# The head of a top-k search passed batch by batch, with the diagonal set in a copy and side work cut into the search's rounds

## The chip, the cores and the metric

The kernel runs on one core of a Trainium2 chip. Time is device microseconds of one execution. Before the change the median of 3 runs is 953.42 us (950.82 to 953.96). The profiled execution took 954.19 us, with a span of 952.5 us from its first instruction to its last.

## The reference, cut to what matters

Four layers work on `x` (4 batches of 256 tokens with 256 features). Each layer makes a conditioning and applies a feed-forward network to it. The change is in the first stage of the kernel, which computes the condition of layer 0 and prepares constants for the rest:

```python
adj = emb_s * emb_t                       # outer product of two rows, per batch
att = softmax(attention_weights, axis=-1) * (1.0 / sqrt(256))
adj = adj * att
adj = adj.at[:, diag, diag].set(-inf)
_, idx = top_k(adj.reshape(g, n * n), 2560)
out = zeros.at[rows, idx].set(1.0)        # 0/1 picture of the 2560 largest, per batch
```

`x = x + L0_ffn(out)` follows. Here `emb_s` is `side`, `emb_t` the row of `cond` and `attention_weights` is `x` itself. The same stage also splits the weights `W0` and `W1` of this network into a high and a low half-precision part; sums the absolute values of the two weights of layer 1 (for their ternary quantization); sums the squares of layer 2's slot matrix `mu` (for its norm); and makes layer 3's `softmax(expert_atom_weights) @ atoms * sigmoid(importance)`.

## The kernel before, in words

The first stage is `phase_topk`. It writes out the instruction list of each engine by hand; semaphores (`s_...`) are the only order between engines, so the order on an engine is the order of the code. Each batch is a picture of 256 x 256 values, held as 128 partitions x 512 values.

*Head.* The SP queue issues four transfers of `x` into `x_tok`, then `side` and `cond_rows`, the weights `w0` and `w1`, `idx`, `eaw`, `atoms`, `imp`, `mu_unit` and the two `bw`. DVE takes row maxima (L386), ACT the exponentials with their row sums (L276), POOL the outer product (L263), DVE the product of all (L394), when all exponentials are done. POOL then sets the diagonal of all batches in two instructions (L268, after all eight products). ACT makes the high part of each weight (L279), DVE the low part (L398), then DVE the indices and the small softmax of `eaw` (L401 to L415, with a transposition on PE, L317). PE transposes the pictures (L325) into PSUM and DVE copies each batch out to `vt` (L424).

*Rounds.* The 2560th largest value is found bit by bit, by 32 rounds for the four batches in two halves `h` of two batches. For each half DVE compares all values with the candidate (`masks`, L430), PE counts the hits with a matmul against ones (L336, eight of 64 columns per batch), ACT copies the 64 sums out of PSUM and adds them (`tally`, L290), and DVE decides on the bit (L440, L442, L446). While one half is counted, DVE works on the other. Round 0 and rounds 16 to 31 compare full values (`vt`), rounds 1 to 15 their upper 16 bits (`keys`). Each round ends on PE with 64 columns of the sum of squares of `mu` (L341), whose squares ACT made in one piece ahead of the loop (L283).

*Tail.* DVE makes for each batch the mask of greater values with its count (L482) and that of equal ones (L483). PE counts ties by row (L350), ACT copies them out (L294), PE sums the counts (L355), ranks the values (L365 to L371) and DVE picks (L488). ACT sums the absolute weights (L297), takes the roots of the norms (L309) and the sigmoid (L311); PE makes the 16 expert deltas last (L378), DVE `gated` from them (L497). A barrier of all engines ends the stage, and `phase_ffns` begins.

## Time and profile before

| what | value |
|---|---|
| median of 3 runs | 953.42 us |
| profiled execution, its span | 954.19 us, 952.5 us |
| mean granted clock of PE | 0.731 |
| first masks of the search | 27.26 us |
| last candidate found | 102.86 us |
| first matmul of the next stage | 120.75 us |

The stage that changes is the first eighth of the span. How to read the rows below: in the order of time, a row is start, busy time, engine, line, operation, what it writes and reads, and in brackets how long the engine was idle before it and what ended that. A row with `xcount` has merged that many instructions in a row. A stretch in the view by stages gives the busy time of each engine with the number of instructions, then the clock granted to PE (1.00 is 2.4 GHz, 0.50 is 1.2 GHz), the share of the DMA engines and GB/s. The clock's column shows 1.00 where nothing was recorded yet, as at the start. Ends of matmuls are modelled, so a busy PE is not PE at its peak.

### The profile page before, as it was taken

To read this page: it belongs to the slowest core of one execution; us is meant where nothing else is said; L and a number is where in the kernel's file an instruction comes from. 1 tells how busy PE (TensorE), PEld (TensorE's weight loads), DVE (VectorE), ACT (ScalarE), POOL (GpSimd) and SP (SyncE) were. 2 spreads that over 40 slices of the span, in tenths; PEclk is the share of its full clock that TensorE was granted. 3 is DMA by queue.
4 is the path that set the end of the run, shared out by engine and by line. 5 is a ranking of instruction groups with operands and counts; after the bars stand their busy time and mean duration, and the time that the engine had idled before them with its cause. 6 is when DMAs were issued, how large, how long until landed. Compare 5 with 4: busy or idle time off the path is not lost. (4 is left out here: it accounts for less than half of the span.)

```text
span 952.5 us, 32210 instructions
## 1 busy us (share of the span) xinstructions
PE 843.0 (89%) x13213; PEld 623.1 (65%) x13213; DVE 561.4 (59%) x2120; ACT 391.0 (41%) x1635; POOL 228.4 (24%) x413
## 2 busy tenths in 40 slices
PE   0888787756999999999999999996599999988998
PEld 0776665535878787878787878764257565665744
DVE  5899688655555544444444444445665757565587
ACT  3555546534333333333333333334435354444421
POOL 5000096002223266632232323234300000000100
PEclk9999888766555555555555555555799999999999
DMA  9500000000000000000000000003000000000000
GB/s 291 176 0 0 1 1 1 0 1 13 3 3 3 3 4 3 3 3 3 3 4 3 3 3 3 3 3 128 0 1 1 1 1 1 1 1 1 1 23 23
DMA packets 10584, 17.26 MB, mean 18 GB/s; under 512 B 2984, under 2 KB 8344, under 8 KB 10008
## 3 DMA queue, kind: packets, MB, share of 16 engines
q1 hardware_dynamic: 10456, 15.44, 4.9%
q8 instruction: 94, 1.54, 0.7%
q14 instruction: 34, 0.28, 0.1%
HBM read 14.39 MB, written 1.05 MB: 16 GB/s over the span
## 5 line engine op out<-in xcount | busy, mean ns | idle before, releaser
L970 PEld LDWEIGHTS psum<-parts,w_hh_parts 128*128 128x128 f16 x8192 | 240.9, 104 | 89.4 <-DVE parts L1111 89.2
L970 PE MATMUL psum<-parts,w_hh_parts 128*128 128x4 f16 (+1 forms) x8192 | 261.0, 168 | 3.6 <-DVE parts L1111 3.3
L883 POOL TENSOR_SCALAR values<-hot,gated_parts 128x256 f16<-128x256 f16 x256 | 122.3, 478 | 272.4 <-DVE parts L1115 248.9
L1015 PE MATMUL psum<-values,hot 128*128 128x256 f16 x512 | 169.3, 434 | 0.0
L1040 ACT ACTIVATE r_gate<-psum 128x8 f32<-128x8 f32 x256 | 46.6, 182 | 239.1 <-PE psum L970 239.1
L1108 DVE TENSOR_TENSOR_SCAN n_in<-r_gate,psum 128x24 f32<-128x24 f32 x256 | 52.1, 204 | 134.8 <-ACT r_gate L1040 134.7
L1111 DVE TENSOR_TENSOR_SCAN parts<-k_gate,steps 128x24 f16<-128x24 f32 x256 | 53.2, 208 | 82.3 <-ACT steps L1047 82.3
L940 PE MATMUL psum<-x_parts,w_ih_parts 128*128 128x64 f16 x576 | 89.7, 319 | 0.0
L1015 PEld LDWEIGHTS psum<-values,hot 128*128 128x128 f16 x512 | 75.1, 180 | 0.0
L1332 POOL TENSOR_TENSOR x_chan<-mu_lo,x_chan 128x256 f16<-128x256 f32 x8 | 5.1, 670 | 250.1 <-ACT x_chan L1731 250.1
L1045 ACT ACTIVATE k_gate<-psum 128x8 f32<-128x8 f32 x256 | 46.3, 181 | 37.3 <-PE psum L970 0.2
L336 PE MATMUL psum<-hit,ones_bf 128*128 128x64 bf16 x1024 | 49.0, 200 | 12.7 <-DVE hit L430 12.7
L1395 PE MATMUL psum<-hot,tok_w 128*128 128x512 f16 x192 | 46.3, 393 | 11.8 <-DVE tok_w L1846 6.9
L336 PEld LDWEIGHTS psum<-hit,ones_bf 128*128 128x128 bf16 x1024 | 38.7, 102 | 22.1 <-DVE hit L430 16.8
L1047 ACT ACTIVATE steps<-n_in 128x8 f32<-128x8 f32 x256 | 52.9, 207 | 0.3 <-DVE n_in L1108 0.3
L1043 ACT ACTIVATE steps<-steps 128x8 f32<-128x8 f32 x255 | 52.8, 207 | 0.0
L1115 DVE TENSOR_TENSOR parts<-steps,parts 128x8 f16<-128x8 f32 x255 | 44.8, 176 | 8.8
L1531 PE MATMUL psum<-w_cat,x_chan 128*128 128x512 f16 (+1 forms) x240 | 48.1, 358 | 0.0
L1358 PE MATMUL psum<-mu_hi,x_chan 128*128 128x512 f16 x128 | 44.2, 396 | 3.7 <-DVE x_chan L1812 2.7
L1112 DVE TENSOR_TENSOR_SCAN steps<-k_gate,steps 128x24 f32<-128x24 f32 x256 | 46.4, 181 | 0.0
L940 PEld LDWEIGHTS psum<-x_parts,w_ih_parts 128*128 128x128 f16 x576 | 46.2, 132 | 0.0
L1457 PE MATMUL psum<-slot_out,mu_unit 128*128 128x256 f16 x384 | 46.1, 281 | 0.0
(333 smaller groups left out, 1342.1 us busy)
## 6 DMA issues: line engine op xcount, KB each, us to landing
w<-in_w_dram SPq DMA_DIRECT2D x2, 1024.0 KB, 10.5
mu_unit<-in_mu_dram SPq DMA_DIRECT2D x1, 2048.0 KB, 14.2
bw<-in_bw_dram SPq DMA_DIRECT2D x2, 1024.0 KB, 17.7
moe_w<-in_moe_w_dram SPq DMA_DIRECT2D x2, 1024.0 KB, 6.0
x_tok<-in_x_dram SPq DMA_DIRECT2D x4, 256.0 KB, 3.5
x_chan<-in_x_chan_dram SPq DMA_DIRECT2D x1, 1024.0 KB, 8.7
out_dram<-junk SPq DMA_DIRECT2D x8, 128.0 KB, 1.7
w_ih<-in_w_ih_dram SPq DMA_DIRECT2D x1, 768.0 KB, 6.9
```

Of the source, the lines that this page charges most:

```text
L336: t = pe.matmul(bank[COUNT_BANK[b]][:, 0:TALLY], ones_bf[:, :], hit[:, b, n * TALLY:(n + 1) * TALLY], start=(n == 0), stop=(n == KC * S // ...
L883: pool.tensor_scalar(values[:, pair % RING, part, :], k.hot[:, 1, n, :], gated_parts[:, part, n, e:e + 1], 0.0, ALU.mult, ALU.add).then_in ...
L940: pe.matmul(gate(q, m, c), w_ih[:, u, c, m * P:(m + 1) * P], x_parts[:, v, c, :].rearrange("p (b t) -> p b t", b=B)[:, :, blk * BLK:(blk + ...
L970: return pe.matmul(out, w, state, start=False, stop=last, skip_group_check=True)
L1015: p = pe.matmul(bank[4 + c][:, 0:D], k.hot[:, 0, n, c * P:(c + 1) * P], values[:, pair % RING, part, :], start=(n == 0 and part == 0), sto ...
L1040: act.activation(r_gate[:, :, 2], bank[R_BANK[q]][:, j * GC:(j + 1) * GC], ACT.Sigmoid, scale=HSC ** -2).then_inc(s["r"], 1)
L1043: act.activation(steps[:, t, :, 1], steps[:, t, :, 2], ACT.Copy, scale=-1.0)
L1047: act.activation(steps[:, t, :, 0], n_in[:, :, 2], ACT.Tanh, scale=HSC ** -2).then_inc(s["n"], 1)
L1108: dve.tensor_tensor_scan(flat(n_in[:, :, :]), flat(r_gate[:, :, :]), bank[N_BANK[q]][:, 3 * j * GC:3 * (j + 1) * GC], 0.0, ALU.mult, ALU.a ...
L1111: dve.tensor_tensor_scan(flat(parts[:, :, :]), flat(k_gate[:, :, :]), flat(steps[:, t, :, :]), 0.0, ALU.mult, ALU.add).then_inc(s["hi"], 1)
L1112: dve.tensor_tensor_scan(flat(steps[:, t + 1, :, :]), flat(k_gate[:, :, :]), flat(steps[:, t, :, :]), 0.0, ALU.mult, ALU.add).then_inc(s[" ...
L1531: t = pe.matmul(bank[MAIN_BANK[n]][:, 0:w], y_parts[:, u, i, c, :], k.w_cat[:, v, c, n * 2 * D:n * 2 * D + w], start=(c == 0 and p == 0), ...
```

## The change

1. SP's order: `eaw` and `idx` go first, then two transfers of `x`, `side` and `cond_rows`, the other two of `x`, then the rest. Each `x` transfer has its own semaphore.
2. Each batch goes through the head by itself: maxima, exponentials, scale (the reciprocals in two groups of two batches) and transposition. The small softmax and the indices stand ahead of this on DVE, and a one-element exponential opens ACT's list.
3. POOL no longer sets the diagonal in `x_tok`. It makes a constant picture `off_diag` (a very large number, and the lowest one on the diagonal). PE transposes the two squares on the diagonal of a batch into one bank and the other two into another; DVE copies the first pair out with a minimum against `off_diag`, ACT copies the second pair.
4. The high parts of the weights are made in sixteen pieces of 256 columns, one in each of rounds 0 to 15, between ACT's tallies of the two halves. The squares of `mu` and the absolute sum of the first `bw` are made in sixteen pieces each in rounds 16 to 31. PE's sum of squares runs in these rounds only, with 128 columns in each. ACT's loop is three loops now, PE's two.
5. The tail has another order: DVE makes the mask of equal values ahead of the greater ones, the low parts of the weights come here, one ahead of `need` and one last; PE makes seven of the deltas at once, mixes tie counts and ranks, and makes the other nine deltas behind the ranks. The absolute sum has 17 columns, which DVE adds up.

The core of the diff (SP's order, POOL's constant and the parts named above are in it; declarations and the renaming of banks are left out):

```diff
+    def rows_in(b):
+        sp.dma_start(x_tok[:, 2 * b:2 * b + 2, :], A["x"][b].rearrange("(j p) d -> p j d", p=P)).then_inc(s_xb[b], 16)
+
+    sp.dma_start(eaw[:, :], A["eaw"]).then_inc(s_eaw, 16)
+    sp.dma_start(idx[:, :], A["idx"]).then_inc(s_idx_in, 16)
+    rows_in(0)
+    rows_in(1)
     sp.dma_start(side[:, :], A["side"]).then_inc(s_rows, 16)
     sp.dma_start(cond_rows[:, :, :], A["cond_rows"].partition_broadcast(P)).then_inc(s_rows, 16)
+    rows_in(2)
+    rows_in(3)
...
+    pc.mark(pool.memset(off_diag[:, :, :], -LOWEST))
...
+    pool.affine_select(out=off_diag[:, :, :], in_=off_diag[:, :, :], compare_op=ALU.not_equal, fill=LOWEST, base=0,
+                       pattern=[[0, KC], [-1, P]], channel_multiplier=1).then_inc(s_diag, 1)
...
-    for j in range(2):
-        pool.wait_ge(s_adj, NT)
-        square = expx[:, j::2, j * P:(j + 1) * P]
-        pool.affine_select(out=square, in_=square, compare_op=ALU.not_equal, fill=LOWEST,
-                           base=0, pattern=[[0, B], [-1, P]], channel_multiplier=1).then_inc(s_diag, 1)
...
+    for b in range(B):
+        act.wait_ge(s_vto, b + 1)
+        act.activation(vt[:, b, P:3 * P], bank[6 + b % 2][:, 0:KC * P], ACT.Copy).then_inc(s_off_copied, 1)
...
+    def high_part(it, src, parts):
+        act.activation(parts[:, 0, :, :].rearrange("p a b -> p (a b)")[:, bass.ds(it * WCH, WCH)], src[:, bass.ds(it * WCH, WCH)],
+                       ACT.Copy, scale=WSC).then_inc(s_whi, 1)
+
+    act.wait_ge(s_w0, 16)
+    with act.Fori(0, 8) as it:
+        tallies(0, it)
+        high_part(it, w0, k.w0_parts)
+        tallies(1, it)
+    act.wait_ge(s_w1, 16)
+    with act.Fori(0, 8) as it:
+        tallies(0, it + 8)
+        high_part(it, w1, k.w1_parts)
+        tallies(1, it + 8)
...
-    act.activation(sq[:, :, :], mu[:, :, :], ACT.Square).then_inc(s_sq, 1)
...
+    with act.Fori(0, HALF) as it:
+        tallies(0, it + HALF)
+        act.activation(sq[:, :, bass.ds(it * SQ, SQ)], mu[:, :, bass.ds(it * SQ, SQ)], ACT.Square).then_inc(s_sq, 1)
+        tallies(1, it + HALF)
+        act.activation(babs[:, bass.ds(it * BCH, BCH)], k.bw[0][:, bass.ds(it * BCH, BCH)], ACT.Abs,
+                       accum_out=bsum[:, bass.ds(it, 1)]).then_inc(s_babs, 1)
...
+        pe.wait_ge(s_adj, 2 * b + 2)
         for c in range(KC):
-            for j in range(2):
-                t = pe.transpose(bank[b % 2][:, c * S + j * P:c * S + (j + 1) * P], expx[:, 2 * b + j, c * P:(c + 1) * P], k.ident[:, :])
+            t = pe.transpose(bank[4 + b % 2][:, c * P:(c + 1) * P], expx[:, 2 * b + c, c * P:(c + 1) * P], k.ident[:, :])
         t.then_inc(s_vt, 1)
-
-    pe.wait_ge(s_mixT, 1)
-    pe.wait_ge(s_mix, 1)
-    with pe.Fori(0, STEPS) as it:
+        if b >= 2:
+            pe.wait_ge(s_off_copied, b - 1)
+        for c in range(KC):
+            t = pe.transpose(bank[6 + b % 2][:, c * P:(c + 1) * P], expx[:, 2 * b + 1 - c, c * P:(c + 1) * P], k.ident[:, :])
+        t.then_inc(s_vto, 1)
...
+    pe.wait_ge(s_mix, 1)
+    with pe.Fori(0, HALF) as it:
+        counts(it)
+    with pe.Fori(0, HALF) as it:
+        counts(it + HALF)
+        pe.wait_ge(s_sq, it + 1)
...
+    pe.wait_ge(s_tot[1], 2 * STEPS)
+    deltas(range(EARLY))
+    pe.wait_ge(s_off, 2)
+    row_ties(0)
+    row_ties(1)
+    rank(0)
+    row_ties(2)
+    rank(1)
+    row_ties(3)
+    pe.wait_ge(s_above, B)
+    pe.wait_ge(s_rowties_copied, 3)
+    pe.matmul(bank[2][:, 0:B], k.ones[:, :], above[:, :], start=True, stop=True).then_inc(s_above_n, 1)
+    rank(2)
+    rank(3)
+    deltas(range(EARLY, NSC)).then_inc(s_delta, 1)
...
+    def diagonal_out(b):
+        dve.wait_ge(s_vt, b + 1)
+        dve.tensor_tensor(vt[:, b, :].rearrange("p (a n) -> p a n", n=P)[:, 0::3, :], bank[4 + b % 2][:, 0:KC * P].rearrange("p (c n) -> p c n", c=KC),
+                          off_diag[:, :, :], ALU.min).then_inc(s_vt_copied, 1)
...
+    scale_rows(0, 4)
+    adjusted(0)
+    maxima(2)
+    adjusted(1)
+    maxima(3)
+    dve.wait_ge(s_diag, 1)
+    diagonal_out(0)
+    scale_rows(4, 8)
+    adjusted(2)
+    diagonal_out(1)
+    adjusted(3)
+    diagonal_out(2)
+    diagonal_out(3)
...
+        dve.tensor_scalar(eq[:, b, :, :].rearrange("p c n -> p (c n)"), vt[:, b, :], thr, None, ALU.is_equal).then_inc(s_mask, 1)
         dve.tensor_scalar(gt[:, b, :], vt[:, b, :], thr, None, ALU.is_gt, ALU.add, accum_out=above[:, b:b + 1]).then_inc(s_above, 1)
-        dve.tensor_scalar(eq[:, b, :, :].rearrange("p c n -> p (c n)"), vt[:, b, :], thr, None, ALU.is_equal).then_inc(s_mask, 1)
...
+    low_part(0, w0, k.w0_parts)
...
+    low_part(1, w1, k.w1_parts)
```

Three places, as the instructions stand on an engine.

ACT ahead of and in the search's loop before (`hot` is the squares of `mu`, `tally` a half's sums, `tk_sum0` and `tk_sum1` tell that PE's counts of a half are there):

```order
L279 ACTIVATE w_parts<-w 128x2048 [waits tk_w0]
L279 ACTIVATE w_parts<-w 128x2048 [waits tk_w1]
L281 ACTIVATE eaw_p,eaw_s<-eaw,eaw_s 8x64 [waits tk_emax]
L283 ACTIVATE hot<-mu_unit 128x4096 [waits tk_mu]
L285 UNCONDITIONAL_BRANCH
L285 ISA
L290 ACTIVATE tally,total<-psum 128x64 [waits tk_sum0]
L289 REGISTER_ALU
L290 ACTIVATE tally,total<-psum 128x64 [waits tk_sum0]
L290 ACTIVATE tally,total<-psum 128x64 [waits tk_sum1] x2
```

and now, up to the end of the first of its three loops:

```order
L292 ACTIVATE x_tok,row_sum<-x_tok,row_max 128x256 [waits tk_max,tk_x3] x2
L295 ACTIVATE vt<-psum 128x256 [waits tk_vto] x4
L308 UNCONDITIONAL_BRANCH [waits tk_w0]
L308 ISA
L301 ACTIVATE tally,total<-psum 128x64 [waits tk_sum0]
L300 REGISTER_ALU
L301 ACTIVATE tally,total<-psum 128x64 [waits tk_sum0]
L304 ISA
L304 ACTIVATE w_parts<-w 128x256
L301 ACTIVATE tally,total<-psum 128x64 [waits tk_sum1] x2
```

The whole weights and squares stood ahead of the loop; a piece of 256 columns now stands inside it, between the two halves, and the loop is entered when `w0` has landed.

DVE in the head before, from the scale of the rows to the first masks (`mix` is the small softmax, turned):

```order
L390 RECIPROCAL row_max<-row_sum 128x8 [waits tk_exp]
L391 TENSOR_SCALAR row_scale<-row_max 128x8 [waits tk_dve]
L394 SCALAR_TENSOR_TENSOR x_tok<-x_tok,row_scale,outer 128x256 [waits tk_outer,tk_dve]
L394 SCALAR_TENSOR_TENSOR x_tok<-x_tok,row_scale,outer 128x256 [waits tk_outer] x7
L398 SCALAR_TENSOR_TENSOR w_parts<-w,w_parts 128x2048 [waits tk_whi] x2
```

and now, from `mix` on:

```order
L476 COPY mix<-psum 64x8 [waits tk_mixT]
L446 RECIPROCAL row_max<-row_sum 128x4 [waits tk_exp]
L447 TENSOR_SCALAR row_scale<-row_max 128x4 [waits tk_dve]
L452 SCALAR_TENSOR_TENSOR x_tok<-x_tok,row_scale,outer 128x256 [waits tk_outer,tk_dve]
L452 SCALAR_TENSOR_TENSOR x_tok<-x_tok,row_scale,outer 128x256 [waits tk_outer]
L441 TENSOR_REDUCE row_scale<-x_tok 128x2 [waits tk_x2]
```

The products of two batches start when four exponentials are there, with the maxima of a later batch between them, and the low parts of the weights are gone from this place.

PE at the end of a round before:

```order
L336 MATMUL psum<-hit,ones_bf 128x64 x7
L341 ISA [waits tk_sq]
L341 MATMUL psum<-hot,ones 128x64
L341 REGISTER_ALU
L341 MATMUL psum<-hot,ones 128x64
L330 REGISTER_ALU
L330 COMPARE_AND_BRANCH
```

and now, at the end of the first of its two loops (sixteen rounds):

```order
L365 MATMUL psum<-hit,ones_bf 128x64 x7
L370 REGISTER_ALU
L370 COMPARE_AND_BRANCH
L372 UNCONDITIONAL_BRANCH
L372 ISA
```

The sum of squares no longer stands behind the counts in these rounds.

## Rows read from the trace of the kernel before

**Rows 1.** The page of the profile, busy time, share of the span and instructions of each engine.

```profile
PE 843.0 (89%) x13213; PEld 623.1 (65%) x13213; DVE 561.4 (59%) x2120; ACT 391.0 (41%) x1635; POOL 228.4 (24%) x413
```

**Rows 2.** Busy times by stretch: length, then PE, PEld, DVE, ACT, POOL; clock, DMA share, GB/s.

```profile
33.50:36.10 2.60, 2.60 (x37) 2.60 (x38) 1.78 (x11) 1.26 (x8) 0.00 (x0) 1.00 0.59 233
36.10:38.00 1.90, 1.90 (x37) 1.90 (x36) 1.28 (x8) 0.81 (x6) 0.00 (x0) 1.00 0.01 2
...
40.00:60.00 20.00, 16.83 (x372) 15.64 (x370) 18.52 (x102) 11.51 (x82) 0.00 (x0) 1.00 0.00 0
...
84.00:100.00 16.00, 13.30 (x234) 10.46 (x230) 15.09 (x66) 8.19 (x52) 0.00 (x0) 1.00 0.00 0
...
108.20:112.60 4.40, 4.40 (x22) 3.13 (x23) 0.91 (x2) 4.37 (x6) 0.00 (x0) 0.50 0.00 2
...
255.00:650.00 395.00, 392.12 (x8783) 310.89 (x8780) 181.61 (x1024) 139.14 (x977) 141.41 (x286) 0.50 0.01 3
```

**Rows 3.** The head in order of time; the last row is the landing of x's four transfers.

```profile
0.80 1.97 SPq L216 DMA_DIRECT2D x_tok<-in_x_dram  x4
...
7.01 0.69 DVE L386 TENSOR_REDUCE row_scale<-x_tok 128x2 f32<-128x512 f32 x1 [7.01 <-DMA x_tok<-in_x_dram]
...
8.86 0.49 ACT L276 ACTIVATE x_tok<-x_tok,row_max 128x256 f32<-128x256 f32 x1
...
9.53 3.66 POOL L263 TENSOR_SCALAR outer<-cond_rows,side 128x256 f32<-128x256 f32 x8 [5.30 <-DMA cond_rows<-in_cond_rows_dram]
...
12.30 1.89 ACT L279 ACTIVATE w_parts<-w 128x2048 f16<-128x2048 f32 x1
...
12.87 3.35 DVE L394 SCALAR_TENSOR_TENSOR x_tok<-x_tok,row_scale,outer 128x256 f32<-128x256 f32 x8
16.15 2.28 DVE L398 SCALAR_TENSOR_TENSOR w_parts<-w,w_parts 128x2048 f16<-128x2048 f32 x1
16.37 5.19 POOL L268 TENSOR_SCALAR_AFFINE_SELECT x_tok<-x_tok 128x512 f32<-128x512 f32 x2 [3.19 <-DVE x_tok L394]
...
27.26 1.66 DVE L430 TENSOR_SCALAR hit<-vt,cand 128x512 bf16<-128x512 f32 x4
...
DMA to landing us min/median/max: 2.8/3.5/4.7
```

**Rows 4.** The slow rounds and the first quick one, in order of time.

```profile
27.79 1.89 PE L336 MATMUL psum<-hit,ones_bf 128*128 128x64 bf16 x32 [1.18 <-DVE hit L430]
...
30.18 0.16 DVE L459 TENSOR_SCALAR reject<-total 128x2 int32<-128x2 f32 x1
...
32.51 0.16 DVE L440 SCALAR_TENSOR_TENSOR reject<-total,bits 128x2 int32<-128x2 f32 x1 [0.26 <-ACT tally L290]
...
35.43 1.09 PE L341 MATMUL psum<-hot,ones 128*128 x4
...
37.85 0.64 PE L341 MATMUL psum<-hot,ones 128*128 x4
37.86 0.16 DVE L440 SCALAR_TENSOR_TENSOR reject<-total,bits 128x2 int32<-128x2 f32 x1 [0.55 <-ACT tally L290]
...
61.55 0.15 DVE L440 SCALAR_TENSOR_TENSOR reject<-total,bits 128x2 int32<-128x2 f32 x1
```

**Rows 5.** A quick round on keys, in order of time.

```profile
49.71 0.15 DVE L440 SCALAR_TENSOR_TENSOR reject<-total,bits 128x2 int32<-128x2 f32 x1
...
49.97 0.22 ACT L290 ACTIVATE tally<-psum 128x64 f32<-128x64 f32 x1 [0.41 <-PE psum L336]
```

**Rows 6.** Masks of one half on full values, in two rounds one after the other.

```profile
84.47 0.88 DVE L430 TENSOR_SCALAR hit<-vt,cand 128x512 bf16<-128x512 f32 x2
...
86.98 0.88 DVE L430 TENSOR_SCALAR hit<-vt,cand 128x512 bf16<-128x512 f32 x2
```

**Rows 7.** The tail, in order of time.

```profile
102.70 0.16 DVE L442 TENSOR_TENSOR cand<-reject,cand_x 128x2 int32<-128x2 int32 x1
...
115.40 3.73 PE L378 MATMUL psum<-mix,atoms 64*128 64x8 f32 x32
```

More of the change, by code:

```diff
@@ L139, in phase_topk @@
     nc, bank = k.nc, k.bank
+    HALF = STEPS // 2
     with ExitStack() as ctx:
@@ L272, in _ @@
         def _(act):
[L273 to L279 removed]
+            act.wait_ge(k.consts_ready, 1)
@@ new lines, in _, with tallies @@
+            for b in range(B):
+                act.wait_ge(s_vto, b + 1)
+                act.activation(vt[:, b, P:3 * P], bank[6 + b % 2][:, 0:KC * P], ACT.Copy).then_inc(s_off_copied, 1)
+            def tallies(h, it):
+                for r in range(2):
+                    b = 2 * h + r
+                    act.wait_ge(s_sum[h], 2 * it + r + 1)
+                    act.activation(tally[:, b, :], bank[COUNT_BANK[b]][:, 0:TALLY], ACT.Copy, accum_out=total[h][:, r:r + 1]).then_inc(s_tot[h], 1)
@@ L342, in _, with deltas, row_ties @@
                 t.then_inc(s_ss, 1)
-            for b in range(B):
+            def deltas(tiles):
+                for s in tiles:
+                    t = pe.matmul(DELTA[:, s * E3:(s + 1) * E3], atoms[:, s * P:(s + 1) * P], mix[:, :], start=True, stop=True)
+                return t
+            def row_ties(b):
                 pe.wait_ge(s_mask, b + 1)
@@ L351, in _, with rank @@
                 t.then_inc(s_rowties, 1)
-            pe.wait_ge(s_rowties_copied, 3)
-            pe.wait_ge(s_above, B)
-            pe.matmul(bank[2][:, 0:B], k.ones[:, :], above[:, :], start=True, stop=True).then_inc(s_above_n, 1)
-            pe.wait_ge(s_off, 2)
-            for b in range(B):
+            def rank(b):
                 out = bank[b % 2]
+                pe.wait_ge(s_above, b + 1)
                 pe.wait_ge(s_rowties_copied, b + 1)
```

141 lines of the change are left out of this document (69 added, 72 removed).

## The prediction

> **What bounds the kernel now.** I read the page first, then the busy times by stage, then the order of time through the first 121 us, since the change touches only that part. The page shows PE as the busiest engine over the whole span [rows 1], but that is an average over stages. In the search PE is busy 16.83 of 20 us and DVE 18.52 of 20 (40 to 60 us, [rows 2]): there DVE is the bound. I split the stage in four: the head (0 to 27.26), the rounds on the 16-bit keys, the rounds on the full values (to 102.86), and the tail (to the barrier at about 119.5).
>
> *Head.* The four transfers of x land 2.8 to 4.7 us after their issue, POOL's outer products start at 9.53, the rows are scaled from 12.87 to 16.22 (L394), and then POOL alone sets the diagonal, 16.37 to 21.56 (L268). Beside it DVE makes the two low parts of the weights (2.28 for the first, L398) and the small work of the expert mix, and only then PE transposes. The first masks start at 27.26 [rows 3].
>
> *Rounds.* The first deciding step is at 30.18, the fourth at 37.86: 7.68 us for three rounds, the first of them 2.33 long (to 32.51). From 37.86 to 61.55 are twelve rounds, 23.69/12 = 1.97 us each [rows 4]. In between PE's rows halve: the four passes of L341 take 1.09 us at 35.43 and 0.64 at 37.85. The granted-clock column shows 1.00 there already, but the durations are those of the lower level, 1.2 GHz, up to some 37.6 us. A quick round is bound by DVE: it starts its decision at 49.71 without having waited, and ACT had waited 0.41 us for the counts before its tally at 49.97 [rows 5]. A round on full values takes 86.98 - 84.47 = 2.51 us [rows 6].
>
> *Tail.* From the last candidate (102.86) to the end of the last expert delta on PE (119.13) are 16.3 us, and one product of DVE follows: the equality masks, the ranks (partly at clock 0.50), and 3.73 us of deltas at the end [rows 2, 7].
>
> **The change, part by part.** The sums are made against the profiled execution, 954.19 us with a span of 952.5; the median of the three runs, 953.42, lies 0.8 lower, and the forecast at the end is moved by that.
>
> 1. *Head.* POOL's diagonal leaves the path (5.19 us); it becomes a minimum in the copy out of PSUM. The two low parts (2 x 2.28) go behind the search. The mix goes to the front, and every batch passes on its own. What is left, with durations of the rows: eaw and idx stand ahead (two issues of 0.49, as for x), so the first x is issued at 1.8 and lands 2.8 later, at 4.6. The four x land over 3.4 us (0.80 + 2.8 to 2.3 + 4.7), 1.13 each, and side with cond_rows took 2.4 more (POOL starts at 9.53); in the new order x1 is there at 5.7, cond_rows at 8.1, x2 at 9.2, x3 at 10.3. POOL's first outer product is out at 8.7. DVE: eaw, two maxima (0.85 each) and five small casts fit ahead of it. Then scale batch 0 (0.85) to 9.7, maxima 2 to 10.6, batch 1 to 11.5, maxima 3 to 12.3, diagonal copy 0 (256 columns, like the 0.42 of one of L394's eight; taken 0.45) to 12.8, the reciprocal pair after ACT's last exponential (two at 0.49 from 12.4) to 13.9, and then 0.85, 0.45, 0.85, 0.45: 16.5. The transposes of batch 3 can start at 16.1 and take up to 0.8 (an estimate, four at the 0.2 of a matmul of the ranks [rows 2]), the last copy ends at 17.4. The masks start at 17.4 instead of 27.26: **-9.9 us**. Bounds: if each batch comes as late after its issue as the last x did (4.7 instead of 2.8) 1.9 us later, -8.0; if the casts and copies overlap better, -11.
>  ACT waits for w0 before its first tally. w0 lands no later than 12.3 [rows 3], and the bytes ahead of it are the same, so it costs nothing; w1 is wanted only after eight rounds.
>
> 2. *Rounds on keys, pieces on ACT.* A piece of 256 columns: an eighth of the 1.89 us of 2048 columns is 0.24 without any fixed share, and an exponential of 256 columns takes 0.49 [rows 3]; taken 0.40. It stands between the tallies of the two halves. In a quick round ACT is free there for 0.41 us [rows 5]. It fits; 0 is taken. If none of it did, 0.40 for 15 rounds, 6.0; below zero nothing, as DVE is the bound.
>
> 3. *Rounds on keys, PE.* L341 is taken out of these rounds. In the quick rounds this gives nothing (DVE). In the slow ones it removes PE's overfull rounds: round 1, 30.18 to 32.51, in which L341 delayed nothing, is the row for it, 2.33 us. But it also changes what PE does before its clock rises. In before the rise came after PE had run without a pause (2.60 of 2.60 and 1.90 of 1.90 us busy [rows 2]), with L341 filling what the counts left; during the first two rounds, which had pauses, it had not come. In the new kernel every round at the lower level has a pause (32 counts in 1.89 us of 2.33 [rows 4]). I take it that the clock stays down through all key rounds: 15 x 2.33 = 34.95 against 7.68 + 23.69 = 31.37: **+3.6 us**. If the clock rises after three rounds: 3 x 2.33 + 12 x 1.97 - 31.37 = -0.7.
>
> 4. *Rounds on full values.* PE now has four passes of 128 columns: at most twice L341, 1.28 us at the higher level and 2.18 at the lower. Higher level: the counts take 1.97 less what L341 and the pauses had, at most 1.34, and with 1.28 that is 2.6 against the round of 2.51, so 0 to 0.1 a round, 0 to 1.6 in all; L341's passes carry a fixed share, so 0 is taken. ACT's two pieces (0.40 each) fit in its gaps, 0.27 us wider than in a quick round, as each half takes 1.255 instead of 0.985. Lower level: 1.9 + 2.18 = 4.1, PE is full, and such a full stretch is what came before the rise in the tail (108.2 to 112.6 at 0.50, PE busy 4.40 of 4.40 [rows 2]). Two rounds at some 3.7: **+2.4 us** (0 to 3.2).
>
> 5. *Tail.* Seven deltas (14 of 32 passes of 3.73 us = 1.6 [rows 7]) stand ahead of the first tie count, while DVE makes the first mask; equality now comes before the count of greater ones. Ranks 0 and 1 run among the masks instead of behind them. But DVE puts a low part (2.28) ahead of `need` and the other at the very end, behind the bsum steps. Counting from the last candidate, clock high: masks to 4.4, low part to 6.8, `need` 6.9, picks 0 and 1 to 8.5, rank 2 from 7.7 (it waits for pick 0), rank 3 to 10.0, nine deltas to 12.1, gated to 12.5, four small steps to 13.4, low part to 15.7: against 16.6 with the product after the deltas, -0.9. With the two first ranks at the lower level (each eleven matmuls, 2.2 us at 4.40/22 each [rows 2], instead of half of it, since PE again has a pause after the search) `need` slips by 1.1: 16.8. With all four low 19.4. Taken: **+0.2** (-0.9 to +2.8). Behind the barrier the work is the same; before, it starts at the lower level too.
>
> Sum: -9.9 + 3.6 + 0 + 2.4 + 0.2 = -3.7: 950.5 against 954.19, and **949.7** against the median.
>
> **The clock, by the trace and by a page.** The rows show three slow rounds before the rise, the last ones without a pause of PE [rows 2, 4]. The Trainium skill (TensorE: Matmul & The Clock Gate, Part 1) says that a short stretch of sustained matmuls releases the clock, and that only long pauses lose it again. By that rule the pauses of some tenths of a microsecond wouldn't matter, the rounds would become quick as early as before, and the sum would be that of the first rival.
>
> **Rivals.**
> - *A: the clock rises early.* Terms 3 and 4 become -0.7 and 0: -9.9 - 0.7 + 0.2 = -10.4, 943.0 from the median. For it: once high, rounds of full values (PE busy 13.30 of 16 us [rows 2]) kept it high. Against it: the slow rounds at the start.
> - *B: the pieces gate the key rounds.* Clock high, but each round longer by 0.40: -9.9 - 0.7 + 6.0 + 0.2 = -4.4, 949.0. For it: the gap is 0.42 and register steps stand ahead of each piece; against it: counts start 0.05 earlier without L341.
> - *C: the batches land late.* As forecast with 1.9 less in the head: 951.6. For it: the front now also holds eaw, idx and two transfers of rows between the batches; against it: the bytes are the same.
> - *D, slower: the clock stays low through the rounds of full values too.* Then PE, with L341 grown to 2.18 us, is the bound of all sixteen: 16 x (3.8 - 2.51) = 20.6 in place of 2.4, and the tail 2.8: -9.9 + 3.6 + 20.6 + 2.8 = +17.1, 970.5. At 1.3 a round it overtakes the gain from three more slow rounds than my two, and from five it could be told apart. For it: PE busy 392 of 395 us at 0.50 exists (255 to 650 us [rows 2]), with other shapes; against it: the same counts with L341 raised it after three rounds.
> - *That it doesn't start earlier* is possible only if the masks wait for something else, such as w0; nothing in the rows points to it.
>
> **How the numbers follow.** Forecast 0.46, A 0.24, B 0.12, C 0.10, D 0.06, 0.02 for the rest. The range: A's 943.0 with a little room below, and above the forecast with its head at -8.0 and its tail at +2.8, 949.7 + 1.9 + 2.6 = 954.2, taken 954.5. Left out are D and the far ends, under 0.2. The forecast's own range is 947 to 953. What a measurement can tell from no change is 0.3%, 2.9 us: faster means under 950.6. A and B nearly all, and two thirds of the forecast's own range, lie there: 0.64. Within 0.3%: 0.28, from the rest of the forecast and C. Slower: 0.08, D and the far ends.
>
> **What would show it.** First masks at 17.4 (step 1). Key rounds: 2.33 us with PE's sixteen counts at some 0.95 to the end of them (forecast), or 1.97 with 0.67 (A), or 1.97 + up to 0.4 with DVE idle before its decision, released by ACT (B). The first rounds on full values at 3.7, then 2.51, and the clock's first rise inside them. Tail from last candidate to last low part 15.7 to 17. The prediction fails if the key rounds are quick from the fourth on, or if no quick round comes at all.

## The result, and the profile after

The changed kernel takes 942.75 us (median of 4 runs, 939.02 to 943.25) against 952.12 of the kernel before (4 runs, 949.48 to 953.96). The ratio is 0.9893, with an interval of 0.9872 to 0.9915: 9.4 us less. Its profiled execution took 943.25 us with a span of 941.3, 10.9 less than the 954.19 of before. The forecast was 949.7. The measured time lies just inside the whole range that was stated (942.5 to 954.5) and outside the forecast's own range of 947 to 953. The sign was right, but the gain forecast, 3.7, is less than half of the one measured; what happened is rival A.

| us from the span's start | before | after | difference | forecast |
|---|---|---|---|---|
| first masks | 27.26 | 18.62 | -8.6 | -9.9 |
| first decision to first masks on full values | 31.75 | 30.70 | -1.05 | +3.6 |
| from there to the last candidate | 40.93 | 40.95 | 0 | +2.4 |
| last candidate to the next stage's first matmul | 17.89 | 16.98 | -0.9 | +0.2 |
| from there to the end | 831.71 | 831.12 | -0.6 | 0 |

The table compares one profiled execution of each kernel; its differences add up to the 11.2 us between the two spans.

The page's row of busy times, the answer to [rows 1], shows PE's share unchanged, which says nothing of the stage at issue:

```profile
PE 833.9 (89%) x13149; PEld 613.5 (65%) x13149; DVE 561.3 (60%) x2124; ACT 397.3 (42%) x1699; POOL 225.0 (24%) x413
```

The head of the changed kernel in order of time (start, busy time, engine, line, operation; in brackets the idle time before and what ended it), in answer to [rows 3]:

```profile
4.46 0.69 DVE L441 TENSOR_REDUCE row_scale<-x_tok 128x2 f32<-128x512 f32 x1 [1.88 <-DMA x_tok<-in_x_dram]
...
7.77 0.17 DVE L447 TENSOR_SCALAR row_scale<-row_max 128x4 f32<-128x4 f32 x1
...
9.33 4.44 POOL L281 TENSOR_SCALAR outer<-cond_rows,side 128x256 f32<-128x256 f32 x8 [4.50 <-DMA cond_rows<-in_cond_rows_dram]
...
9.93 1.23 DVE L452 SCALAR_TENSOR_TENSOR x_tok<-x_tok,row_scale,outer 128x256 f32<-128x256 f32 x2 [2.00 <-POOL outer L281]
...
15.43 0.88 DVE L452 SCALAR_TENSOR_TENSOR x_tok<-x_tok,row_scale,outer 128x256 f32<-128x256 f32 x2
...
18.28 0.42 DVE L456 TENSOR_TENSOR vt<-psum,off_diag 128x256 f32<-128x256 f32 x1 [0.51 <-PE psum L351]
18.62 1.66 DVE L495 TENSOR_SCALAR hit<-vt,cand 128x512 bf16<-128x512 f32 x4
```

DVE is ready for the first batch at 7.9 and waits 2.00 us for POOL, which waits for the condition rows. POOL's 5.19 us of diagonal and the two low parts of [rows 3] are gone from this path. From POOL's start to the first masks are 9.29 us here, and 9.23 to 9.30 in the six later profiles that have the same head (`a_again`, `a_oldtail`, `c_lowearly`, `c_pool`, `d_pad1`, `d_pad2`). What varies is the landing of the condition rows: POOL starts between 8.61 and 9.79, and the masks stand between 17.89 and 19.09. The -8.6 of the table is one value out of -8.2 to -9.4.

PE in the first rounds, in the same kind of view, and then DVE's decisions there, in answer to [rows 4]:

```profile
19.15 1.89 PE L365 MATMUL psum<-hit,ones_bf 128*128 128x64 bf16 x32 [0.49 <-DVE hit L495]
22.34 2.03 PE L365 MATMUL psum<-hit,ones_bf 128*128 128x64 bf16 x32 [1.30 <-DVE hit L495]
24.68 1.82 PE L365 MATMUL psum<-hit,ones_bf 128*128 128x64 bf16 x32 [0.31 <-DVE hit L495]
...
50.67 0.67 PE L365 MATMUL psum<-hit,ones_bf 128*128 128x64 bf16 x16 [0.32 <-DVE hit L495]
51.12 0.22 ACT L301 ACTIVATE tally<-psum 128x64 f32<-128x64 f32 x1 [0.41 <-PE psum L365]
```

```profile
21.54 0.16 DVE L524 TENSOR_SCALAR reject<-total 128x2 int32<-128x2 f32 x1
...
23.88 0.16 DVE L505 SCALAR_TENSOR_TENSOR reject<-total,bits 128x2 int32<-128x2 f32 x1 [0.27 <-ACT tally L301]
...
26.20 0.16 DVE L505 SCALAR_TENSOR_TENSOR reject<-total,bits 128x2 int32<-128x2 f32 x1 [0.26 <-ACT tally L301]
...
28.18 0.15 DVE L505 SCALAR_TENSOR_TENSOR reject<-total,bits 128x2 int32<-128x2 f32 x1
```

The first two rounds take 2.34 and 2.32 us, and from 26.20 on each takes 1.98 or 1.97. PE's durations say the same: the clock is at its higher level (2.4 GHz) from about 26 us, as sixteen counts then take 0.67 us and 32 had taken 2.03. These durations are what the level is read from, since the clock's column shows 1.00 throughout the search of this kernel, in slow rounds too. Where the column does record the lower level (1.2 GHz), in `c_pool` below, 32 counts take 2.02 us, as in the slow rounds here. The transfers still running are not what makes a round slow: the DMA engines are fully busy in the slow rounds (a share of 1.00 from 21.5 to 23.9) and in the first quick one (1.03 from 26.2 to 28.2), and in `d_pad1` below rounds are slow from 40 to 60 us with a share of 0.00.

PE got to the higher level with a pause of 0.31 us in between and without the sum of squares. Before, three rounds took 7.68 us; the second and third of them, in which L341 stood behind the counts, took 2.74 and 2.61, and the rise came no earlier. The counts of a slow key round took the same 2.03 us there:

```profile
30.98 2.03 PE L336 MATMUL psum<-hit,ones_bf 128*128 128x64 bf16 x32 [0.39 <-DVE hit L430]
```

The piece on ACT in a quick round, in the kernel after, and then the wait that stood in its place before:

```profile
49.62 0.41 ACT L304 ACTIVATE w_parts<-w  x1
50.13 0.22 ACT L301 ACTIVATE tally<-psum 128x64 f32<-128x64 f32 x1
```

```profile
50.98 0.23 ACT L290 ACTIVATE tally<-psum 128x64 f32<-128x64 f32 x1 [0.43 <-PE psum L336]
```

A round on full values, and the tail (the last row is cut off where the view ends):

```profile
54.03 0.80 PE L365 MATMUL psum<-hit,ones_bf 128*128 128x64 bf16 x16 [0.45 <-DVE hit L495]
...
54.72 0.70 PE L376 MATMUL psum<-hot,ones 128*128 x4
54.74 0.88 DVE L495 TENSOR_SCALAR hit<-vt,cand 128x512 bf16<-128x512 f32 x2
...
57.25 0.88 DVE L495 TENSOR_SCALAR hit<-vt,cand 128x512 bf16<-128x512 f32 x2
...
92.94 1.82 PE L381 MATMUL psum<-mix,atoms 64*128 64x8 f32 x14
...
94.70 1.04 PE L390 MATMUL psum<-ones_bf,eq 128*128 128x128 bf16 x8
95.87 0.37 PE L401 MATMUL psum<-eq,eq_off 128*128 128x256 bf16 x1
...
97.55 2.29 DVE L552 SCALAR_TENSOR_TENSOR w_parts<-w,w_parts 128x2048 f16<-128x2048 f32 x1
...
98.22 0.27 PE L401 MATMUL psum<-eq,eq_off 128*128 128x256 bf16 x1
...
100.02 0.16 DVE L561 TENSOR_SCALAR need<-psum 128x4 f32<-128x4 f32 x1 [0.18 <-PE psum L422]
...
106.77 2.27 DVE L552 SCALAR_TENSOR_TENSOR w_parts<-w,w_parts 128x2048 f16<-128x2048 f32 x1
...
110.17 1.23 PE L635 MATMUL psum<-picked,w_parts 128*128 128x256 f16 x5 [4.07 <-PEq L86]
```

The round is 57.25 - 54.74 = 2.51 us, as in [rows 6]; four passes of 128 columns take 0.70 us where those of 64 took 0.64 [rows 4]. The last low part ends at 109.04, and PE enters the next stage behind it. In the tail the clock falls without a pause of PE: the seven deltas (92.94) follow the last counts at once, and the granted clock is 0.70 from 94 to 95 us and 0.50 from 95.0 to 97.7, then 1.00 again.

### The profile page after: what moved, and what is told of

Same layout as the page of the kernel before. It is cut to its first block and busy times, and to the rows that moved or that the text cites. A ratio compares the mean times of both kernels' runs of the same rounds, so it can differ in the third digit from the quotient of the medians.

```text
span 941.3 us, 32188 instructions
## 1 busy us (share of the span) xinstructions
PE 833.9 (89%) x13149; PEld 613.5 (65%) x13149; DVE 561.3 (60%) x2124; ACT 397.3 (42%) x1699; POOL 225.0 (24%) x413
## 3 DMA queue, kind: packets, MB, share of 16 engines
HBM read 14.39 MB, written 1.05 MB: 16 GB/s over the span
## 6 DMA issues: line engine op xcount, KB each, us to landing
w<-in_w_dram SPq DMA_DIRECT2D x2, 1024.0 KB, 10.9
```

## The experiments

Twelve runs follow. A time without an interval (`a_again`, `a_shift`, `d_pad1`, `d_pad2`) is one execution; ratios are to the kernel before, run beside it.

**The changed kernel again** (`a_again`).

> The changed kernel once more, one profiled execution. In its first profile two of the fifteen key rounds were slow (2.34 and 2.32 us between decisions) and the clock rose inside the second. Theory P (the number of slow rounds is a matter of when the clock is looked at, not of what the program does): the number differs between executions of one and the same kernel, one to four slow rounds, and the last candidate moves by 0.3 to 0.4 us for each. Theory Q (the number is fixed by the program, two): again 2, last candidate within 0.2 us of 93.2. The head (first masks at 18.6) should be the same by both; if the transfers' landing is what varies, the masks move instead.

It took 945.2 us (kernel before 953.16). The same program this time had three slow key rounds instead of two (2.34, 2.32, 2.32), so the number of slow rounds is not fixed by the program. The masks stood at 17.89, 0.73 us earlier, because the condition rows landed 0.72 earlier (POOL starts at 8.61).

**The search started later** (`a_shift`).

```diff
+            for b in range(B):
+                c1.mark(dve.memset(gt[:, b, :], 0.0))
+            c1.wait()
```

> The changed kernel with four extra writes of zeros (512 values each) on DVE ahead of the first masks, so that the search starts some 1 us later. Nothing else changes. Theory P (when the clock is looked at): the count of slow rounds may go either way, 1 to 4, and the rise falls at about the same time after the launch (25 to 27 us) or one step later. Theory Q (PE's own work decides): the rise moves with the search by 1 us and two rounds are slow again.

944.24 us. Masks at 19.64, two slow rounds and then quick ones. A start 1.0 to 1.8 us later than in the two executions above leaves the rise two rounds into the search. As the number varies by itself, this run decides nothing between its two theories. What it adds is a third profile in which the key search does not stay at the lower level. In the end ten profiles have this PE loop without padding, and all rise after two to four slow rounds (four in `a_whead`).

**The kernel before, with L341 out of the first sixteen rounds** (`b_sqlate`; 128 columns in each of the others).

```diff
-            with pe.Fori(0, STEPS) as it:
+            def counts(it):
...
+            with pe.Fori(0, HALF) as it:
+                counts(it)
+            with pe.Fori(0, HALF) as it:
+                counts(it + HALF)
```

> The kernel before, with its sum of squares of mu (L341) left out of rounds 0 to 15 and made with 128 columns in each of rounds 16 to 31; nothing else changed. It does alone what the changed kernel does to PE in the key rounds. The theory of the prediction (without L341 PE has a pause in every slow round and the clock stays down through all key rounds): fifteen intervals of 2.33 us, first masks on full values 3.6 us later than before (65.5 instead of 61.9), then two of some 3.7 us; the time 5 to 6 us longer, ratio 1.006. The rival (the clock rises after a few rounds whether or not PE pauses some tenths): 2 to 4 slow rounds of 2.33, the rest 1.97, first masks on full values 0.4 to 1.1 us earlier; ratio 0.999 to 1.000.

Ratio 0.9996 (0.9982 to 1.0009). Two key rounds were slow (2.33 and 2.32 us) and the rest took 1.96 to 1.98: this is the rival of its expectation, not the theory of the prediction. PE in its first rounds on keys, in order of time:

```profile
31.33 2.03 PE L337 MATMUL psum<-hit,ones_bf 128*128 128x64 bf16 x32 [1.30 <-DVE hit L436]
33.66 1.66 PE L337 MATMUL psum<-hit,ones_bf 128*128 128x64 bf16 x32 [0.30 <-DVE hit L436]
35.98 0.67 PE L337 MATMUL psum<-hit,ones_bf 128*128 128x64 bf16 x16 [0.66 <-DVE hit L436]
```

Sixteen counts take 0.67 us from 35.98 on. The rise does not need the sum of squares, and to take it out by itself moves the time by less than this can tell.

**The pauses made wider.** These runs test what I had believed of the clock. One copy more, which nothing reads, stands behind each half's decision in 14 key rounds (`d_pad1`), or two (`d_pad2`):

```diff
             with dve.Fori(0, UPPER) as it:
                 for h in range(2):
                     decide(h, it, keys)
+                    for q in range(1):
+                        dve.tensor_copy(pad[:, q, :], vt[:, q, :])
```

> The changed kernel with one further VectorE copy of 128x512 behind each half's decision in the first 14 looped rounds on keys (28 copies that nothing reads). About 0.3 to 0.4 us a copy, so some 8 to 11 us longer. Theory S (at the low clock the counts themselves fill TensorE, so the pauses are short there and the clock rises; pauses widened to 0.4 us and more a half keep it low): the rounds stay at the low clock while they are padded, 2.9 to 3.2 us a round throughout, and come down only in the rounds on full values. Rival R (the clock rises with the counts whatever the pauses): two to four rounds at the low level and then 2.5 to 2.8 us a round at the high one.

> As the run before it, with two copies behind each half's decision (56 copies). Theory S (wide pauses keep the clock low): every padded round at the low clock, TensorE busy 1.9 us of some 3.6 to 3.8, and the clock rises first in the rounds on full values. Rival R (the clock rises with the counts whatever the pauses): high from the third to the fifth round on, TensorE busy 1.3 us of some 3.4 to 3.6.

951.96 and 963.08 us. All 14 padded rounds took 2.64 to 2.65 us in the first and 3.31 to 3.33 in the second, and none was at the higher level. PE in the first one, from its first loop to full values, in order of time:

```profile
30.82 1.04 PE L366 MATMUL psum<-hit,ones_bf 128*128 128x64 bf16 x16 [0.28 <-DVE hit L496]
...
59.89 1.03 PE L366 MATMUL psum<-hit,ones_bf 128*128 128x64 bf16 x16 [0.28 <-DVE hit L496]
...
63.45 1.20 PE L377 MATMUL psum<-hot,ones 128*128 x4
64.44 1.62 PE L366 MATMUL psum<-hit,ones_bf 128*128 128x64 bf16 x32
66.33 0.71 PE L377 MATMUL psum<-hot,ones 128*128 x4 [0.28 <-ACT hot L322]
```

Sixteen counts take 1.04 us at 30.82 and still 1.03 at 59.89, with 0.28 us of pause in front of each half; the changed kernel has one pause of 0.31 for both halves. The rise comes between 64.4 and 66.3 us, after PE has run through its counts and L377 with no pause. So what I forecast for the changed kernel exists, a key search at the lower level throughout, but at rounds of 2.64 us and not at 2.32. Where the change lies between them, and whether the second pause of a round or the time that a round gains decides, no run separates. And the other way round: at the higher level each half has a pause of 0.32 us behind 0.67 of work (50.67 above), and the level holds. The Trainium skill (TensorE: Matmul & The Clock Gate, Part 1) says that only long pauses lose the clock again; these quick rounds agree, and the tail above does not, where it fell while PE went from counts to deltas without a pause. Of its rule that a short sustained stretch releases the clock, the ten unpadded profiles are an example; with 0.28 us in front of each half the level stayed down for some 37 us, in one execution.

**The weights' parts back in the head** (`a_whead`). ACT's two whole high parts and DVE's two low parts ahead of the masks, all else as changed:

```diff
+            for src, parts, loaded in ((w0, k.w0_parts, s_w0), (w1, k.w1_parts, s_w1)):
+                act.wait_ge(loaded, 16)
+                act.activation(parts[:, 0, :, :].rearrange("p a b -> p (a b)"), src[:, :], ACT.Copy, scale=WSC).then_inc(s_whi, 1)
...
+            low_part(0, w0, k.w0_parts)
+            low_part(1, w1, k.w1_parts)
```

> The changed kernel with its work on the weights of layer 0 put back into the head in whole pieces: ACT makes both high parts behind its last copies, DVE both low parts behind its last diagonal copy and ahead of the first masks; no pieces in rounds 0 to 15 and no low parts in the tail. By the sum: masks later by the two high parts' first (1.9, ACT starts it at 19.1) and the two low parts: 19.1 + 1.9 + 1.9 + 2.3 = 25.2, so +6.6; tail shorter by the last low part, 2.3, as the first hides behind PE; net +4.3, ratio 1.0045. Rival (the piece inside the rounds costs something too): the key rounds become shorter than 1.97 us, net under +3. Rival (both low parts cost in the tail): the tail shorter by 4.6, net +2.

949.62 us, ratio 0.9966 (0.9949 to 0.9982): of the gain of 1.1% only 0.3% is left. DVE in its head (the last row is cut off where the view ends):

```profile
20.64 4.49 DVE L509 SCALAR_TENSOR_TENSOR w_parts<-w,w_parts 128x2048 f16<-128x2048 f32 x2 [2.32 <-ACT w_parts L298]
25.05 1.27 DVE L487 TENSOR_SCALAR hit<-vt,cand 128x512 bf16<-128x512 f32 x3
```

The masks stand 6.4 us later than in the changed kernel: 2.3 of waiting for ACT and 4.4 of products, less 0.4 because the condition rows landed earlier here. The tail is 2.1 shorter (14.90 against 16.98), and four key rounds were slow instead of two, 0.7. That makes 5.0, and the span is 4.9 longer; the expectation had 4.3. No quick round became shorter (1.96 to 1.98), so the pieces cost the key rounds nothing.

**The diagonal back on POOL** (`a_pooldiag`), with a plain copy out of PSUM:

```diff
+            for j in range(2):
+                pool.wait_ge(s_adj, NT)
+                square = expx[:, j::2, j * P:(j + 1) * P]
...
+                pool.affine_select(out=square, in_=square, compare_op=ALU.not_equal, fill=LOWEST,
+                                   base=0, pattern=[[0, B], [-1, P]], channel_multiplier=1).then_inc(s_diag, 1)
```

> The changed kernel with the diagonal put back on POOL: two instructions on x_tok after all eight products, all transpositions behind them, the copy out of PSUM without the minimum; order of the rest as changed. By the sum of the head: the products end at some 16.6 (two diagonal copies less ahead of them), POOL's two take 5.2, the first masks come 5 to 6 us later than the 18.6 of the changed kernel (23.6 to 24.6), the rest moves with them; time +5 to +6, ratio to the kernel before 0.995. Rival (the early start is due to the new order of transfers and of the mix alone, and the diagonal is hidden): masks within 1 us of 18.6, ratio 0.989 to 0.990.

946.44 us, ratio 0.9937 (0.9916 to 0.9958). Masks at 22.31, 3.7 us later, and the span 3.8 longer: it passes straight through. The expectation had 5 to 6, with POOL's two instructions at the 5.2 us of the kernel before. They took 1.22:

```profile
17.40 1.22 POOL L283 TENSOR_SCALAR_AFFINE_SELECT x_tok<-x_tok 128x512 f32<-128x512 f32 x2 [3.48 <-DVE x_tok L455]
```

DVE had nothing to do beside them here. In the kernel before, where they took 5.19 us from 16.37 on [rows 3], it made the two low parts at the same time, the first at 16.15 and the second here:

```profile
18.76 2.30 DVE L398 SCALAR_TENSOR_TENSOR w_parts<-w,w_parts 128x2048 f16<-128x2048 f32 x1 [0.34 <-ACT w_parts L279]
```

So about 4 us of POOL's 5.19 were not work of its own. That it stood still while DVE worked is read from these times; no run changes this alone.

**PE's old order in the tail** (`a_oldtail`; all tie counts, then all ranks, then all deltas):

```diff
-            deltas(range(EARLY))
...
+            for b in range(B):
+                row_ties(b)
...
+            for b in range(B):
+                rank(b)
+            deltas(range(NSC)).then_inc(s_delta, 1)
```

> The changed kernel with PE's old order in the tail: the four tie counts, the sum of counts, the four ranks, all sixteen deltas, then bsum; DVE's order as changed. From the last candidate to the first matmul of the next stage the changed kernel took 16.98 us (before 17.89). By the sum: ranks from 5.2 behind the last candidate, with the clock low for part of them, deltas in one piece at the end (3.7 instead of 2.1): 18.5 to 21, so +1.5 to +4, ratio to the kernel before 0.991 to 0.993. Rival (DVE is the bound of the tail and PE's order is worth nothing): 17.0, ratio 0.989.

946.59 us, ratio 0.9938 (0.9921 to 0.9954). From the last candidate to the next stage's PE 19.84 us against 16.98, within the 18.5 to 21 expected: 2.9 more, of which the deltas behind the ranks are 1.6 (3.74 us in one row, against 2.17).

**One low part earlier in the tail** (`c_lowearly`), between picks 1 and 2, where DVE waited 0.89 us for a rank (pick 2 is the third):

```diff
+            pick(0)
+            pick(1)
+            low_part(1, w1, k.w1_parts)
+            pick(2)
...
-            low_part(1, w1, k.w1_parts)
```

> The changed kernel with the low part of w1 moved on DVE from its last place to between the second and the third pick. There DVE waits 0.89 us for the third rank and then 0.37 for ACT's roots. By the rows the third pick ends at 104.67 instead of 103.26, mu_inv and the fourth pick follow to 106.6, and the last small step ends at some 107.6 instead of 109.04: -1.5 us, ratio to the changed kernel 0.9984. Rival (the end of the tail is something else, such as the barrier or ACT's sigmoid): 0.

941.85 us (940.7 to 942.32), ratio 0.9887 (0.987 to 0.9904). The tail is 14.82 us against 16.98, 2.2 less where 1.5 were expected; its DVE in order of time:

```profile
101.98 2.28 DVE L552 SCALAR_TENSOR_TENSOR w_parts<-w,w_parts 128x2048 f16<-128x2048 f32 x1
104.18 0.74 DVE L557 TENSOR_SCALAR picked<-psum,need 128x512 f16<-128x512 f32 x1
...
107.43 0.17 DVE L579 RECIPROCAL bscale<-step_q 128x2 f32<-128x2 f32 x1
```

In whole executions the gain over the changed kernel is within the intervals: it is the lowest median here, not one shown to be faster.

**Both low parts on POOL during the search** (`c_pool`). POOL is idle there, so this should be free:

```diff
+            for w, (src, parts) in enumerate(((w0, k.w0_parts), (w1, k.w1_parts))):
+                pool.wait_ge(s_whi, 8 * w + 8)
+                pc.mark(pool.tensor_scalar(src[:, :], src[:, :], WSC, 0.0, ALU.mult, ALU.add))
+                pc.wait()
+                pool.tensor_tensor(parts[:, 1, :, :].rearrange("p a b -> p (a b)"), src[:, :],
+                                   parts[:, 0, :, :].rearrange("p a b -> p (a b)"), ALU.subtract).then_inc(s_wlo, 1)
```

> The changed kernel with both low parts taken from DVE and made by POOL in the rounds (each a scale of 2048 values in place and a subtraction, after its eight high pieces). POOL is idle there. If POOL doesn't disturb DVE: the tail loses the last low part, 2.3 us, and the first one's place is free too: -2.3 to -2.6, ratio to the changed kernel 0.9975. Rival (the two share a way to memory: in the changed kernel's head two products of DVE took 1.23 us beside POOL's outer products and 0.88 after them): DVE's masks or decisions are drawn out while POOL works, some 20 us; if by the same 1.4, +8 us in all, and the rounds in that stretch show it.

952.7 us, ratio 0.9998 (0.9981 to 1.0014): the whole gain is lost. POOL, then DVE, in order of time:

```profile
35.99 1.90 POOL L285 TENSOR_SCALAR w<-w 128x2048 f32<-128x2048 f32 x1 [22.54 <-ACT w_parts L311]
37.97 4.06 POOL L287 TENSOR_TENSOR w_parts<-w,w_parts 128x2048 f16<-128x2048 f32 x1
```

```profile
36.14 6.04 DVE L502 TENSOR_SCALAR hit<-keys,cand 128x512 bf16<-128x512 bf16 x2
...
42.55 0.62 DVE L502 TENSOR_SCALAR hit<-keys,cand 128x512 bf16<-128x512 bf16 x2
```

Two masks that take 0.62 us together took 6.04, until POOL was done at 42.03; the round was 7.57 us instead of 1.97. PE shows that each of the two masks came through only when one of POOL's two instructions had ended:

```profile
38.09 0.41 PE L372 MATMUL psum<-hit,ones_bf 128*128 128x64 bf16 x8 [1.86 <-DVE hit L502]
42.23 3.98 PE L372 MATMUL psum<-hit,ones_bf 128*128 128x64 bf16 x56 [3.73 <-DVE hit L502]
```

```profile
42.20:44.50 2.30, 2.02 (x32) 1.71 (x33) 2.07 (x12) 1.25 (x7) 0.00 (x0) 0.50 0.00 0
```

It happened again from 57.74 on (7.85). Between its counts PE paused 1.86 and 3.73 us, and the clock fell to 0.50: a slow round of 2.32 follows the first of these rounds. The low parts gone from DVE gave back 1.6 us in the tail (15.34 against 16.98). The Trainium skill (SBUF — State Buffer, Who interferes with whom) says that GpSimd and certain VectorE instructions take one shared pair of ports for a whole instruction, and that the other blocks fully. This trace agrees: each mask stood still for one of POOL's instructions.

**The condition rows fetched earlier.** The changed kernel waits for them for 2.00 us; here their transfer goes ahead of the second batch's, by itself (`c_cond`) and with the earlier low part (`c_both`):

```diff
             rows_in(0)
-            rows_in(1)
             sp.dma_start(side[:, :], A["side"]).then_inc(s_rows, 16)
             sp.dma_start(cond_rows[:, :, :], A["cond_rows"].partition_broadcast(P)).then_inc(s_rows, 16)
+            rows_in(1)
```

> The changed kernel with the transfer of the condition rows and their factors issued ahead of the second batch's rows. Theory (the first eight outer products wait for this transfer, and the first batch's adjusted rows for them): the outer products start at 8.3 us instead of 9.33, the first masks stand at 17.7 to 18.1 instead of 18.62, the execution gains 0.5 to 0.9 us, ratio to the kernel before 0.9885 (the changed kernel 0.9893). Rival (the second batch's maxima come later by as much and VectorE then waits for them): masks at 18.6 or later, ratio 0.989 to 0.990.

> The changed kernel with two moves: the transfer of the condition rows and their factors issued ahead of the second batch's rows instead of behind them, and the second weight's low part formed between the second and the third pick. Theory (the head waits for the condition rows, the tail for the second low part): masks at about 17.8 us instead of 18.6, end of the search to the next stage's first weight load 14.8 instead of 17.0 as in the kernel that has the second move alone; together 2.2 to 3.0 us less than the changed kernel, 940.2 us, ratio to the kernel before 0.986 to 0.988, and below the second move alone (941.85). Rival (the second batch's rows, now later, cost what the condition rows gain): masks at 18.6 as before the move, ratio as with the second move alone, 0.9887.

Both theories missed: 945.3 us, ratio 0.9933 (0.9907 to 0.996), which is also beyond the rival, and 943.18, ratio 0.9908 (0.9886 to 0.9929), whose interval just reaches the rival's 0.9887. The head of the first of them:

```profile
8.26 3.68 POOL L281 TENSOR_SCALAR outer<-cond_rows,side 128x256 f32<-128x256 f32 x8 [3.43 <-DMA cond_rows<-in_cond_rows_dram]
```

```profile
9.33 0.69 DVE L441 TENSOR_REDUCE row_scale<-x_tok 128x2 f32<-128x512 f32 x1 [4.12 <-DMA x_tok<-in_x_dram]
...
12.48 0.88 DVE L452 SCALAR_TENSOR_TENSOR x_tok<-x_tok,row_scale,outer 128x256 f32<-128x256 f32 x2
```

POOL did start 1.07 us earlier than in the changed kernel's profile, though its start there varies (8.61 to 9.79), and in `c_both` it came at 9.04. But the second batch's rows now landed last, at 9.33 instead of by 5.26, and its maximum stands ahead of the first batch's product in DVE's order, as do the small casts: the product came at 12.48 instead of 9.93, the masks at 20.56 instead of 18.62 (21.33 in `c_both`), outside the 17.89 to 19.09 of the kernels with the changed order. The rival had the place right and priced it at nothing.

## Why the prediction was wrong, step by step

*Step 1, the head: right in kind, 1.3 us short.* Taken -9.9, measured -8.6, between the bounds given (-8.0 to -11). From POOL's first product to the masks the sum has 9.3 us (8.1 to 17.4) and 9.29 were measured, so all of the miss is one term. The transfer with the condition rows was put at 2.4 us behind the transfer ahead of it, from a head in which four transfers of x were ahead. It was mis-sized: POOL could start at 9.33 instead of 8.1, and at no less than 8.61 in any profile with this order. With only the first x ahead it came 8.26 - 4.33 = 3.93 us behind it (`c_cond`). Undone alone, the diagonal is worth 3.7 us and the weights 6.4, by `a_pooldiag` and `a_whead`. That is 10.1 in sum, more than the 8.6 between the two kernels, in which POOL's two instructions and DVE's low parts had lain beside one another. The 5.19 us that the prediction took for POOL's work also hold waiting: with DVE idle the same two instructions took 1.22 (`a_pooldiag`). The sum did not suffer, as both were taken out together.

*Step 2, the pieces on ACT: right, with nothing to spare.* A piece took 0.41 us (0.40 taken), a quick round 1.97 as before; rival B did not happen. The piece fills the wait ahead of the second half's tally, which had been 0.43 (50.98 above): that tally now follows it with no wait (50.13). The 0.41 that ACT still waits for counts (51.12 above) is the other half's.

*Step 3, the clock in the key rounds: this step failed, by 4.65 us.* Taken +3.6, measured -1.05. From [rows 2, 4] I read that the rise had come behind a stretch that L341 filled, and took every round with a pause for one that keeps the level down. But at the lower level the counts of both halves run as one stretch of 2.03 us, and there is one pause of 0.3 a round, against two of 0.32 at the higher one. The 1.89 us of 2.33 in the prediction is the row of round 0 [rows 4], not of a key round (30.98 above), and made the rounds look emptier than they are. Rounds without L341 rise by themselves: in `b_sqlate`, and in all ten unpadded profiles with the changed loop. `d_pad1` and `d_pad2`, one execution each, show that rounds with wider pauses do stay at the lower level, so the mechanism exists and was put where it does not hold. The price that I had given for an early rise, -0.7, goes with three slow rounds, and `a_again`, which had three, shows it (31.01 us against 31.75). The -1.05 goes with the two slow rounds of the profiled execution. L341 was not needed for the rise; it lengthened two rounds by 0.4 and 0.3 us.

*Step 4: what hung on step 3.* Taken +2.4 for two full rounds at the lower level; measured 0, as the clock was already up. The part at the higher level was right: 0 for 128 columns. The price was too high even on its own premise: in `d_pad1` and `d_pad2`, which do reach the full values at the lower level, one round there took 3.06 us and the others 2.50 to 2.52, which is 0.55 and not 2.4. The four passes of 128 columns had been put at 2.18 us for the lower level, twice L341; they took 1.20 (63.45 in `d_pad1`), where four of 64 took 1.09 [rows 4].

*Step 5, the tail: the sum with the clock high was right, the value taken was not.* The last low part ends 15.85 us behind the last candidate (15.7 in the prediction), the stage is 0.9 shorter (-0.9 there). I took +0.2 for two ranks at the lower level, because PE would pause after the search, and `need` later by 1.1 for it. PE did not pause (92.94 above) and the clock fell all the same, but only the first tie counts and the first rank ran at the lower level: matmuls of 256 columns took 0.42 us until 97.5 and 0.27 from 97.9 on. `need` came 6.8 us behind the last candidate, as in the sum for the higher level (6.9). DVE was busy with the low part until 99.84 and waited 0.18 us for PE, so a slow rank beside it cost nothing.

*The rivals.* A is what the runs show. That its 943.0 comes so close to the measured 942.75 is partly luck: its head was 1.3 too good, and against that stand 0.35 for one slow round fewer, 1.1 in the tail and 0.6 behind the stage, for which it had no term. C's kind of lateness exists, in the condition rows instead of the batches. D did not occur; `d_pad1` shows that even after a whole key search at the lower level the clock rises within the first two rounds on full values, which take 2.51 us from then on, so D's condition did not hold there either. The rule quoted from the Trainium skill gave the better forecast. I had weighed it against two stretches of one trace and given it 0.24; those stretches showed only that the rise came after a full stretch, never that a slightly less full one would have failed.

## What to carry to other kernels

Where a clock's level is a term of the sum, a stretch ahead of one rise is not proof of what the rise needs; a round that is bound by another engine at the higher clock can be nearly full at the lower one, and lift itself. Work moved off the path into an idle engine's gaps cost nothing on ACT, and on POOL it cost ten microseconds of the whole time: what matters is whether the two engines block one another. The same holds for a duration taken from a profile: POOL's 5.19 us were 1.22 once DVE was idle beside it, so look at what ran at the same time before a row is used as a price. When a transfer is moved forward, look for the first instruction, in program order, that waits for the one moved back.

## What the hardware showed that was not expected

- Two masks on bf16 values beside POOL's two instructions on the weights: 6.04 us instead of 0.62 (`c_pool`).
- Two selects of POOL on 128x512 values: 5.19 us beside DVE's low parts (before), 1.22 by themselves (`a_pooldiag`).
- The clock fell in the tail of the changed kernel while PE made passes of 8 columns without a pause (0.70 from 94 to 95 us, 0.50 from 95.0 to 97.7).
- With pauses of 0.28 us in front of each half the lower level lasted for 14 rounds (`d_pad1`); with one of 0.3 a round it rose within two to three (four in `a_whead`), and with pauses of 0.32 a half the higher one was kept.
- The same program had two slow rounds in one execution and three in another.
- Four passes of 128 columns took 0.70 us, of 64 columns 0.64; at the lower level 1.20 and 1.09.
